# An attention block with a folded weight product: the first TensorE work is made of pieces and has no warm-up

### What is the reference?

```python
def attn(x, Wq, Wk, Wv, Wo, bo):
    q = softmax(x @ Wq, axis=-1)
    k = softmax(x @ Wk, axis=-2)             # over the tokens
    v = x @ Wv
    ctx = einsum('bnd,bne->bde', k, v) * scale
    return (einsum('bnd,bde->bne', q, ctx) / 512) @ Wo + bo

def ffn(x, kernel, bias, a, b):
    w = quantise_int4(kernel)                # one scale for the matrix
    return x @ w + bias + (x @ a) @ b

x = layernorm(x + attn(x, ...))              # x: 8 x 2048 x 512, weights 512 x 512
x = layernorm(x + ffn(x, ...))
```

### What does the change do?

The two dummy products and their memset's signal go. Block 0 of the folded product is split into pieces like the others, so it is 12 products of pieces rather than four unsplit fp32 ones, and waits for the split. In the queue of loads the first tile of xT comes ahead of Wk, and Wk comes as four loads of one chunk each with a semaphore each; ScalarE splits the first tile of xT before Wk, chunk by chunk, and the first key product waits for one chunk at a time.

```diff
-WARM = 2
 def walk(do):
     for m in range(CH):
         step("VO", m)
+    step("X", 0)
     for c in range(CH):
         step("WK", c)
-    step("X", 0)
     step("X", 1)
...
# SyncE
-                sp.dma_start(wk32, Wk.rearrange("(c p) n -> p c n", p=P)).then_inc(wk_loaded, 16)
                 xt(0)
+                for c in range(CH):
+                    sp.dma_start(wk32[:, c, :], Wk[chunk(c), :]).then_inc(wk_loaded[c], 16)
                 xt(1)
...
# ScalarE
             def VO(m):
-                if m == 0:
-                    return
                 act.wait_ge(vo_loaded[m], 16)
...
             def WK(c):
-                act.wait_ge(wk_loaded, 16)
+                act.wait_ge(wk_loaded[c], 16)
...
# VectorE
             def setup():
-                V.memset(kmax[:, :], 0.0).then_inc(S["warm_zeros"], 1)
...
             def VO(m):
-                if m == 0:
-                    return
                 for w in (WV, WO):
-                    dve.wait_ge(S["vop_high"], 2 * m - 1 + w)
+                    dve.wait_ge(S["vop_high"], 2 * m + 1 + w)
...
# TensorE
-            def warm():
-
-                pe.wait_ge(S["warm_zeros"], 1)
-                for _ in range(WARM):
-                    mm(TURN[0][:, 0:3 * P], kmax[:, 0:P], kmax[:, 0:3 * P], start=True, stop=True)
-
             def VO(m):
-                if m == 0:
-                    warm()
-
-                    pe.wait_ge(vo_loaded[m], 16)
-                    for c in range(CH):
-                        mm(SUMS[c][:, :], vo32[:, m, WV, chunk(c)], vo32[:, m, WO, :], start=True, stop=False)
-                    return
-                pe.wait_ge(S["vop_low"], 2 * m)
+                pe.wait_ge(S["vop_low"], 2 * m + 2)
                 for c in range(CH):
                     high, low = vop[:, m, WV, HI, chunk(c)], vop[:, m, WV, LO, chunk(c)]
-                    mm(SUMS[c][:, :], high, vop[:, m, WO, HI, :], start=False, stop=False)
+                    mm(SUMS[c][:, :], high, vop[:, m, WO, HI, :], start=m == 0, stop=False)
...
             def K(t):
-                if t == 0:
-                    pe.wait_ge(S["wk_low"], CH)
+                def pieces_there(c):
+                    if t == 0:
+                        pe.wait_ge(S["wk_low"], c + 1)
+
                 pe.wait_ge(S["xt_low"], t + 1)
...
```

More of the change, by code:

```diff
@@ L339, in build @@
             z_mean z_negmean z_var z_rstd z_shift out_ready last_ready vop_high vop_low vo_psum vo_high vo_low wk_high wk_low
-            wq_high wq_low ffn_high a_high a_low b_scaled b_high b_low ones_set u_psum u_high u_low warm_zeros
+            wq_high wq_low ffn_high a_high a_low b_scaled b_high b_low ones_set u_psum u_high u_low
             consts ffn_steps w_abs_ready w_max_ready kmaxT kmax_col_ready kmax_spread kmax_row kshift_ready
@@ L344, in build @@
         vo_loaded = [sem(f"vo_loaded{m}") for m in range(CH)]
-        wk_loaded, wq_loaded, ffn_loaded, ab_loaded, bo_loaded = (
-            sem(f"{n}_loaded") for n in ("wk", "wq", "ffn", "ab", "bo"))
+        wk_loaded = [sem(f"wk_loaded{c}") for c in range(CH)]
+        wq_loaded, ffn_loaded, ab_loaded, bo_loaded = (
+            sem(f"{n}_loaded") for n in ("wq", "ffn", "ab", "bo"))
         xt_loaded = [sem(f"xt_loaded{k}") for k in range(len(XT_LOADS))]
@@ L520, in X @@
                 if t == TILES - 2 * CH:
-                    act.wait_ge(S["vo_psum"], CH - 1)
+                    act.wait_ge(S["vo_psum"], CH)
                 nc.scalar.activation(xp[:, t, HI, :], rows[:, t, :], copy).then_inc(S["xt_high"], 1)
@@ L905, in K @@
                     pe.wait_ge(S["k_stored"], t - 1)
-                product(PROJ[t % 2][:, :], from_xp(t), lambda piece, c: wk[:, piece, c, :]).then_inc(S["k_psum"], 1)
+                product(PROJ[t % 2][:, :], from_xp(t), lambda piece, c: wk[:, piece, c, :], pieces_there
+                        ).then_inc(S["k_psum"], 1)
             def KT():
```

### What does the profiler show before the change?

How to read it: one execution, slowest core, us unless ns; L and a number is a source line. 1 busy time by engine, 2 the same in 40 slices (tenths; PEclk the granted TensorE clock), 3 DMA queues, 4 the chain that set the end, 5 groups by cost and what they waited for, 6 DMA issues and landing times.

```text
span 277.5 us, 3417 instructions; the slowest of 8 cores (274.7 to 277.5 us)
## 1 busy us (share of the span) xinstructions
PE 268.8 (97%) x1097; PEld 219.1 (79%) x1097; DVE 179.4 (65%) x336; ACT 122.0 (44%) x217; POOL 83.3 (30%) x146
## 2 busy tenths in 40 slices
PE   6999999999999999999999999999999999999991
PEld 2588888888888888888888888888888888887781
DVE  0554667694347687456744645776778878888784
ACT  1463555342374466535642412254333536355622
POOL 1000024000033133213220000113565587667942
PEclk9988888888888888888888888999999999999997
DMA  7999995221003223212121020255636645553533
GB/s 173 256 341 311 302 311 179 75 77 39 2 0 95 58 76 125 64 41 76 38 75 39 2 77 0 76 168 164 200 124 182 178 146 163 160 173 129 190 115 114
DMA packets 32369, 35.48 MB, mean 128 GB/s; under 512 B 3328, under 2 KB 19840, under 8 KB 32352
## 3 DMA queue, kind: packets, MB, share of 16 engines
q1 hardware_dynamic: 27744, 26.88, 34.0%
q10 hardware_dynamic: 4608, 8.39, 8.0%
HBM read 22.68 MB, written 12.58 MB: 127 GB/s over the span
## 4 chain that ended last, share of the span: by engine, by line
PE 76%; DVE 7%; POOL 5%; DMA 4%; issue 3%; ACT 3%; SPq 1%; ACTq 0%; POOLq 0%; DVEq 0%
PE bank L870 16%; PE bank L871 16%; PE bank L872 16%; PE bank L936 6%; PE bank L934 6%; PE bank L935 6%; PE bank L1006 3%; PE bank L890 2%; POOL xp L474 2%; DVE moments L805 2%; DMA keys<-in_WvTo 2%; DVE x_turned L736 1%; DMA turned<-x_turned 1%; POOL stats L481 1%; ACT rows L619 1%
## 5 line engine op out<-in xcount | busy, mean ns | idle before, releaser
L464 POOL TENSOR_TENSOR keys<-keys,kmax 128x512 f32<-128x512 f32 x16 | 20.6, 1288 | 70.3 <-DVE xnp L639 28.8
L1006 PE MATMUL bank<-wk,xp 128*128 128x512 f32 (+1 forms) x136 | 32.2, 379 | 0.0
L1006 PEld LDWEIGHTS bank<-wk,xp 128*128 128x128 f32 x136 | 24.4, 188 | 4.9
L872 PE MATMUL bank<-wk,xp 128*128 128x512 f32 x64 | 27.7, 433 | 0.0
L870 PE MATMUL bank<-wk,xp 128*128 128x512 f32 x64 | 27.7, 433 | 0.0
L871 PE MATMUL bank<-wk,xp 128*128 128x512 f32 x64 | 27.7, 433 | 0.0
L870 PE MATMUL bank<-wq,xp 128*128 128x512 f32 x64 | 27.3, 427 | 0.0
L619 ACT ACTIVATE rows<-rows,stats 128x512 f32<-128x512 f32 x16 | 13.1, 816 | 32.0 <-POOL stats L486 31.4
L871 PE MATMUL bank<-wq,xp 128*128 128x512 f32 x64 | 27.1, 423 | 0.0
L872 PE MATMUL bank<-wq,xp 128*128 128x512 f32 x64 | 27.0, 423 | 0.0
L568 ACT ACTIVATE exp_q<-bank,q_negmax 128x512 f32<-128x512 f32 x16 | 10.9, 683 | 34.3 <-DVE q_negmax L732 31.7
(11 more groups left out here) (125 smaller groups left out, 578.3 us busy)
## 6 DMA issues: line engine op xcount, KB each, us to landing
rows<-in_x SPq DMA_DIRECT2D x16, 256.0 KB, 7.3
turned<-ffn ACTq DMA_DIRECT2D x16, 256.0 KB, 2.0
ffn<-turned SPq DMA_DIRECT2D x64, 64.0 KB, 2.2
turned<-x_turned ACTq DMA_DIRECT2D x16, 256.0 KB, 2.9
keys<-turned SPq DMA_DIRECT2D x64, 64.0 KB, 2.5
out_dram<-rows SPq DMA_DIRECT2D x16, 256.0 KB, 2.5
rows<-in_xT SPq DMA_DIRECT2D x3, 1024.0 KB, 17.7
keys<-in_WvTo SPq DMA_DIRECT2D x4, 512.0 KB, 7.7
```

Of the source, the lines that this page charges most:

```text
L464: tt(keys[:, j, :], keys[:, j, :], kshift[:, :], ALU.subtract).then_inc(S["k_shifted"], 1)
L872: last = mm(bank, left(LO, c), right(HI, c), start=False, stop=c == CH - 1)
L1006: mm(bank[:, part], xp[:, t, piece, chunk(c)], ffn[:, HI, c, part], start=c == 0 and piece == HI, stop=False)
```

### What were the times without the change?

| | |
|---|---|
| time, median of 3 runs | 279.43 us (279.4 to 279.44) |
| the profiled execution | 279.81 us |
| its span on the slowest core (core 6) | 277.5 us |
| spans of the eight cores | 274.7 to 277.5 us |
| TensorE products (PE) | 268.8 us busy, 97% of the span |
| TensorE weight loads (PEld) | 219.1 us, 79% |
| VectorE (DVE) | 179.4 us, 65% |
| ScalarE (ACT) | 122.0 us, 44% |
| GpSimd (POOL) | 83.3 us, 30% |
| chain that ended last | PE 76%, DVE 7%, POOL 5%, DMA 4%, others 8% |

### What did the forecast say?

TensorE bounds the start: beginning near 7.2 us, 4.6 to 6.6 us at the lower level, then 8 to 9.5 us, puts key products 0.5 to 1.6 us later; forecast 280.3 us, range 279.1 to 281.3 us.

### What happened to the run time?

Change in run time: +0.53%.

The kernel after takes 280.9 us against 279.41 us for the kernel before on the same chip: ratio 1.0053, 95% interval 1.0038 to 1.0067. It is slower by about 1.5 us. The profiled execution took 281.23 us; its slowest core is now core 7, with a span of 279.1 us.

The account below looks back on a forecast made before the run.

Parts of the forecast that it names:

- the wait for the split: Start of block 0: its 12 products wait for ScalarE copies and VectorE subtractions, 1.95 us as read from block 1.
- TensorE is the limit, and what moves the first key product moves the end: Slowest core's start: TensorE runs without a hole from 5.28 us to the first key product at 20.70 us.
- The dummy products delayed nothing and were counted as nothing: Kernel start: the two dummy products from 1.44 us delayed nothing, so removing them got no term in the sum.
- TensorE would begin near 7.2 us: First product of block 0: weights at about 5.28 us plus 1.95 us of splitting gives about 7.2 us.
- The lower level holds for 4.6 to 6.6 us, 11 to 15 products: After 7.2 us: products cost an estimated 0.43 us each at 1.2 GHz, until 12 to 14 us.
- The rest runs mostly at 0.81, which sets in near 14.3 us: Remaining 33 to 37 products before the key products: mostly at granted clock 0.81, 0.26 us each, 8 to 9.5 us.
- Loading the key weights by chunks helps little: Before the first key product: chunked loads of the key weights gain little, since TensorE did not wait for them.
- The way to the other side, a lower level of 3.6 us and a later cut: Before the key products: 40 products at about 0.225 us finish near 19.8 us; about 278.6 us; faster given 0.16.

### Why was the prediction right, and where its steps missed?

The forecast was 280.3 us, slower by 0.9 us, from 279.1 to 281.3 us; measured were 280.9 us, slower by 1.5 us (ratio 1.0053, 1.0038 to 1.0067). The direction and the wait for the split were right; the size was short by 0.6 us, and the forecast of 0.9 us lies below the measured interval (about 1.1 to 1.9 us).

The main cause: on the last core TensorE runs without a hole from its first folded product to the key products, so its start sets the end, and the change moves that start. The first product of the folded weights now waits for the split, 1.94 us on the mean of the eight cores (4.92 to 6.86 us), and most or all of the 12 products of block 0 then run at the lower clock level, 0.43 us each. What comes back is less: 0.93 us on the mean (14.58 to 13.65 us from the first folded to the first key product), and 0.41 us of that is the new order of loads, which alone brings 14.58 to 14.17 us. The first key product comes 1.0 us later on the mean and 1.76 us later on the last core (20.70 to 22.46 us). The parts, each measured against the kernel before:

| kernel | block 0 | dummies | time, us | ratio | first key product, mean | last core |
|---|---|---|---|---|---|---|
| before | unsplit | two | 279.4 | 1 | 19.50 | 20.70 |
| new order of loads alone | unsplit | two | 279.6 | 0.9999 (0.9978 to 1.0019) | 19.16 | 20.93 |
| new order of loads, no dummies | unsplit | none | 280.01 | 1.0019 (1.0001 to 1.0038) | 19.74 | 21.02 |
| new order of loads, block 0 in pieces, dummies kept | pieces | two | 280.25 | no interval | 20.06 | 21.24 |
| the whole change | pieces | none | 280.9 | 1.0053 (1.0038 to 1.0067) | 20.51 | 22.46 |
| the whole change, five dummies | pieces | five | 279.81 | 1.0001 (0.9975 to 1.0026) | 19.47 | 20.23 |

The means of the first key product, from one execution of each kernel, add up: the new order of loads gives 0.34 us back (19.50 to 19.16), dropping the dummies costs 0.58 us with block 0 unsplit (19.16 to 19.74) and 0.45 us with it in pieces (20.06 to 20.51), and splitting block 0 costs 0.90 us with the dummies (19.16 to 20.06) and 0.77 us without (19.74 to 20.51). By these means most of the loss is the split, a smaller part the dummies, none the order of loads. The split costs nothing that shows in the time if TensorE is at its upper level when it ends: with five dummies, which run up to the first product on six of eight cores, the loss is gone (279.81 us) although that product starts later still, at 7.31 us.

Step by step:

- *TensorE is the limit, and what moves the first key product moves the end.* Right. From the first key product to the first product of attention it took 153.3 to 153.5 us on every core, before and after, and the slowest span grew by 1.6 us where its first key product came 1.76 us later.
- *The dummy products delayed nothing and were counted as nothing.* Wrong as a term of the sum. They delayed nothing, but without them the kernel with block 0 unsplit and the new order of loads takes 280.01 us instead of 279.6 us, and its key products start 0.58 us later on the mean. The intervals of the two times overlap, so the mean start carries this. The forecast read the dummies' worth from one core, on which they had given nothing: there the unsplit product held TensorE 5.97 us. On another core of the kernel before, core 3, the same product took 3.62 us after the same dummies, although its weights landed latest of all. What two dummies give before a hole is uneven: with the new order of loads alone, core 3 had a hole of 1.65 us rather than 2.00 us, and the product took 5.49 us. In the kernel before:

```profile
1.44 2.93 PE L882 MATMUL bank<-kmax 128*128 128x384 f32 x4 [1.44 <-DVE kmax L642]
...
6.37 3.70 PE L890 MATMUL bank<-keys 128*128 128x512 f32 x8 [2.00 <-DMA keys<-in_WvTo]
...
9.99 0.50 PE L895 MATMUL bank<-xp 128*128 128x512 f32 x1
```

- *TensorE would begin near 7.2 us.* The split was sized well (1.95 us forecast, 2.01 us on the last core, 1.94 us on the mean), but the landing was that of one core. The slowest core after had its weights at 6.26 us and began at 8.27 us. This is the step that failed in size: TensorE began 1.07 us later than forecast, and the first key product came at 22.46 us, just past the 21.2 to 22.3 us expected. The latest landing now sets the time. One as late, at 6.37 us, was already in the trace of the kernel before, on core 3, where the 3.62 us of its unsplit product had made up for it.
- *The lower level holds for 4.6 to 6.6 us, 11 to 15 products.* Right on the last core: 12 products ran from 8.27 to 13.55 us, a cheaper one came after 13.76 us, and the level held for about 5.6 us. Over the eight cores it held for 3.2 to 5.6 us. The Trainium skill, "TensorE: Matmul & The Clock Gate", Part 1, says that the throttled state is the default and that activity releases it; the trace agrees, with 0.43 us for each early product and 0.23 us later.
- *The rest runs mostly at 0.81, which sets in near 14.3 us.* Wrong. After the later start the cut came later too, at 14.7 to 18.1 us on the eight cores, and at 18.0 us on the last one, so about half of its 36 products ran at 0.23 us. They took 8.91 us (13.55 to 22.46), inside the 8 to 9.5 us that the forecast had. The cost of a product at a grant of 1.0, put at 0.21 us from 0.26 us at 0.81, was too low: it is 0.23 us at the upper level, also on the slowest core of the kernel before (core 6, at 14.1 us).
- *Loading the key weights by chunks helps little.* Right: 0.9999 (0.9978 to 1.0019) for the new order of loads alone. It took away the waits of three cores that were not last, which brings the mean start 0.34 us forward. The forecast counted this and the dummies as nothing, and on the mean the two partly cancel: 0.34 us gained, 0.45 to 0.58 us lost. That is luck.
- *The way to the other side, a lower level of 3.6 us and a later cut.* The first part came on core 4 (3.15 us), but the cut came at 15.3 us, too early for 40 products at about 0.225 us, as each took 0.26 us from there on. Its first key product was at 20.58 us instead of 20.55 us: no gain even there, and it is not the last core.

### What carries over to other kernels?

Where TensorE runs without a hole, its start is part of the time. It pays to replace work that it could begin at once by cheaper work that must first be prepared only if the preparation is shorter than what the cheaper work saves. Here it was not: with the split alone put in, without dummies either way, TensorE began 1.91 us later (4.95 to 6.86 us on the mean) and saved 1.14 us (14.79 to 13.65 us). Idle time of TensorE ahead of its first product was worth filling with dummy products up to that product, not only in part: with five the kernel took 279.81 us, with two and then a hole 280.25 us (without an interval), with none 280.9 us. Too many cost as well: on four cores five dummies held the first product back by 0.2 to 1.2 us. On eight cores such a start must be read on all of them. A core on which the first load lands late can set the time, at 6.26 us on the last core here against 5.28 us on the core that was last before, and which core that is can change with the kernel and the execution.

### What did the runs show of the hardware?

- The cut to 0.81 has nearly a fixed length here. It began at 10.5 to 14.6 us and ended at 172.9 to 174.8 us on the cores of the kernel before, and at 14.7 to 18.1 us and 176.8 to 178.8 us after: 160 to 164 us on every core, worked out from the granted clock and from the distance between products (0.23 us without the cut, 0.26 us in it). A later start hardly shortens it, it moves it. It is not the stage of the kernel that ends it: on cores 0 and 1 before it ended at 174.0 and 174.2 us, though core 1 had begun its key products 1.9 us earlier (17.94 and 19.86 us). The end on the slowest core, before (first line) and after (the other two):

```profile
176.00:178.00 2.00, 2.00 (x10) 1.63 (x9) 0.90 (x2) 0.45 (x1) 0.00 (x0) 1.00 0.15 47
```

```profile
176.00:178.00 2.00, 2.00 (x10) 1.65 (x9) 0.89 (x2) 1.07 (x3) 0.00 (x0) 0.81 0.35 131
178.00:180.00 2.00, 2.00 (x10) 1.64 (x9) 0.83 (x2) 0.23 (x1) 0.00 (x0) 0.95 0.14 39
```

- The cut falls on pairs of cores, and a pair can escape it. With two dummies and block 0 in pieces, the spans and mean granted clocks of the profiled execution were:

```profile
core 0: 255.6 us, clock 0.994
core 1: 257.4 us, clock 0.996
core 2: 276.5 us, clock 0.880
core 3: 278.0 us, clock 0.879
core 4: 257.2 us, clock 0.995
core 5: 255.6 us, clock 0.994
core 6: 277.1 us, clock 0.890
core 7: 276.6 us, clock 0.880
```

Cores 0, 1, 4 and 5 ended some 20 us earlier, which does nothing for the time while another pair is cut. The Trainium skill, "TensorE: Matmul & The Clock Gate", Part 1, says that the peak-current limiter takes the whole die to 13/16 of the clock; here two cores of a die were cut and two were not, and the measurement decides. How often it happened differs: at least one pair escaped in all six executions of this kernel, in 23 of 29 of the kernel before and in 3 of 8 of the kernel after, but in none of ten with five dummies. What makes a pair escape was not tried and stays open.

- The granted clock reads 1.00 in the first stretch of products at 0.43 us (8.3 to 13.6 us on core 7 of the kernel after), and 0.50 for the same distance once the level had been up and fell (8 to 11 us on core 2 with two dummies and block 0 in pieces). At the start of an execution the level is better read from the distance between products.
